# Combine weights of units 23 to 31 taken through memory instead of through one-hot products, with a later first maxima step and the group mask on GpSimd

## The edit

- For units 23 to 31 TensorE no longer makes the one-hot product. At unit 12 it sums the three bf16 parts of all combine weights once for each block (two matmuls with 32 columns of `SEL`, 512 tokens each), ScalarE copies the result to `O`, and SyncE stores it to DRAM as fp32. From there two DMAs for each unit spread its two rows over 64 partitions each, into a ring of three slots `CW`, from which VectorE multiplies. A slot's next load waits for the multiplication three units earlier.
- `HID` has 13 slots instead of 16.
- The three steps of the group mask move from VectorE to GpSimd, between the clearing of `V` 0 to 2 and 3 to 7.
- The maxima of block 0 start at unit 10 instead of 9, with three fills there instead of two; values of block 0, the q and k parts of block 1, the high parts of weight chunk 2 each come one unit later; weight chunk 2 is loaded after the silu of unit 2 instead of unit 0; the copies into `V` are split over two units.

```diff
--- before.py
+++ after.py
...
     GU_SLOTS = 2
...
     UPC = CHUNK * NBLK
-    HID_SLOTS = 16
+    HID_SLOTS = 13
+    SPREAD_SLOTS = 3
+    FIRST_SPREAD = 23
     HH_SLOTS = 4
...
     ATT_AT = {19: 0, 33: 1}
-    PARTS_AT = 7
+    PARTS_AT = 8
     COMBINE_AT = 6
-    HIGH_AT = {0: 1, 4: 2, 9: 3, 13: 4, 17: 5, 21: 6, 25: 7, 28: 8}
+    HIGH_AT = {0: 1, 5: 2, 9: 3, 13: 4, 17: 5, 21: 6, 25: 7, 28: 8}
     FIRST_WEIGHTED = 10
...
     BURST_WEIGHTED = 8
...
-    V_AT = {5: (0, 0), 6: (0, 1), 20: (1, 0), 21: (1, 1)}
-    ROWS_AT = {10: [("c", 0)], 17: [("m", 0)], 31: [("m", 1)]}
-    MAX_FROM = {9: 0, 22: 1}
-    MAX_STEP = 2
+    V_AT = {6: (0, 0), 7: (0, 1), 20: (1, 0), 21: (1, 1)}
+    ROWS_AT = {10: [("c", 0)], 12: [("w", 0)], 17: [("m", 0)], 31: [("m", 1)]}
+    MAX_FROM = {10: 0, 22: 1}
+    MAX_STEPS = ((3, 2, 2, 2, 2, 2), (2, 2, 2, 2, 2, 2, 1))
     QB = 32
...
     MAX_FILLS = -(-NT * H // MAX_HEADS)
-    MAX_AT = {n + i: (b, MAX_STEP * i, min(MAX_STEP * (i + 1), MAX_FILLS))
-              for n, b in MAX_FROM.items() for i in range(-(-MAX_FILLS // MAX_STEP))}
+    MAX_AT = {n + i: (b, sum(MAX_STEPS[b][:i]), sum(MAX_STEPS[b][:i + 1]))
+              for n, b in MAX_FROM.items() for i in range(len(MAX_STEPS[b]))}
+    assert all(sum(steps) == MAX_FILLS for steps in MAX_STEPS)
     beside = {n: [] for n in range(UNITS)}
...
         if n in ROWS_AT:
...
         q_dram = [dram(f"q{b}_dram", [P, NR, TB], bf16) for b in range(NBLK)]
...
         ki_dram = dram("ki_dram", [P, NR, WIN], bf16)
+        cw_dram = dram("cw_dram", [NBLK, E, TB], f32)
         ident = sb("ident", [P, P])
...
         SG = sb("SG", [P, 2, TB])
         HID = sb("HID", [P, HID_SLOTS, TB])
+        CW = sb("CW", [P, SPREAD_SLOTS, TB])
         HH = sb("HH", [P, HH_SLOTS, TB], f32r)
         HL = sb("HL", [P, HH_SLOTS, TB], f32r)
...
         s_nm = sem("max_parts_done")
...
         s_rg = sem("route_group_steps")
+        s_rt = sem("route_groups_taken")
+        s_rm = sem("route_mask_steps")
         s_rw = sem("route_weights_done")
...
         s_cb = sem("combine_broadcast")
+        s_cws = sem("combine_rows_stored")
+        s_cwl = [sem(f"combine_rows_spread{i}") for i in range(SPREAD_SLOTS)]
         s_gr = sem("gate_ready")
         s_sg = sem("silu_done")
...
                     sp.dma_start(QS[M_ROW + a:M_ROW + a + 1, :, :],
                                  MT[a * H:(a + 1) * H, :]).then_inc(s_mr, 16)
+            def spread(n):
+                j, b = divmod(n, NBLK)
+                k = n - FIRST_SPREAD
+                if k >= SPREAD_SLOTS:
+                    sp.wait_ge(s_hid, n - SPREAD_SLOTS + 1)
+                for i in range(2):
+                    e = 2 * j + i
+                    sp.dma_start(CW[i * I:(i + 1) * I, k % SPREAD_SLOTS, :],
+                                 cw_dram[b, e:e + 1, :].broadcast_to([I, TB])).then_inc(s_cwl[k % SPREAD_SLOTS], 16)
             def store(b):
                 sp.wait_ge(s_fa, b + 1)
...
             sp.wait_ge(*filled("x", NBLK - 1))
...
                 sp.dma_start(XR[:, b, :], x_t[b]).then_inc(s_xr, 16)
+            sp.wait_ge(*used("w", 0))
+            sp.dma_start(cw_dram.rearrange("b e t -> (b e) t"), O[0:NBLK * E, :]).then_inc(s_cws, 16)
             max_rows(0)
...
             for s in range(SEQ):
...
                 own = slice(s * L, (s + 1) * L)
...
                 load_stacks(1, s)
+            sp.wait_ge(s_cws, 16)
+            for n in range(FIRST_SPREAD, FIRST_SPREAD + SPREAD_SLOTS + 2):
+                spread(n)
             max_rows(1)
+            for n in range(FIRST_SPREAD + SPREAD_SLOTS + 2, SH * NBLK):
+                spread(n)
             for b in range(NBLK):
                 store(b)
...
                 for i, x, y in ((slice(0, 2), slice(0, 2), slice(2, 4)), (2, 0, 1), (3, 2, 3), (4, 0, 3), (5, 1, 2)):
                     pool.tensor_tensor(pairs[:, :, i], four[:, :, x], four[:, :, y], ALU.add).then_inc(s_rg, 1)
+            def route_group_mask():
+                pool.wait_ge(s_rt, 1)
+                pool.tensor_scalar(GR[:, :, 0:NGRP], GR[:, :, 0:NGRP], TAKEN, None, ALU.is_equal).then_inc(s_rm, 1)
+                pool.wait_ge(s_rm, 1)
+                pool.tensor_tensor(MS[:, :, :].rearrange("p t (g a) -> p t g a", g=NGRP),
+                                   SB_[:, :, :].rearrange("p t (g a) -> p t g a", g=NGRP),
+                                   GR[:, :, 0:NGRP].rearrange("p t (g a) -> p t g a", a=1)
+                                   .broadcast_to([P, NTA, NGRP, E // NGRP]), ALU.mult).then_inc(s_rm, 1)
+                pool.wait_ge(s_rm, 2)
+                pool.tensor_scalar(flat(MS), flat(MS), 0.0, None, ALU.add).then_inc(s_rm, 1)
             def selection():
                 diagonal = [ident[0:3 * E, a * E:(a + 1) * E] for a in range(3)]
...
             weights_low(0)
             key_init_parts()
-            def values_cleared():
-                for u in range(SEQ * NQ):
+            def clear_values(u0, u1):
+                for u in range(u0, u1):
                     pool.memset(V[:, u, :], 0.0).then_inc(s_vz, 1)
+            def values_ones():
                 pool.wait_ge(s_vz, SEQ * NQ)
...
                     d0 = (i * DH + HALF) % (2 * HALF)
...
                 if n in HIGH_AT:
...
                 if n == 0:
-                    values_cleared()
+                    clear_values(0, 3)
+                    route_group_mask()
+                    clear_values(3, SEQ * NQ)
+                    values_ones()
                 if n == COMBINE_AT:
...
                     selection()
...
                                                MRP[:, t, :, :].rearrange("p a e -> p (a e)"), identb[:, :])
                 last.then_inc(s_fr, 1)
+            def combine_sums(b):
+                dst = fill("w", b)
+                pe.wait_ge(s_sel, 3)
+                pe.wait_ge(*used("c", 0))
+                for a in range(NBLK):
+                    last = nc.tensor.matmul(dst[a * E:(a + 1) * E, :], SEL[:, 0:E * I:I],
+                                            CTP[:, a * TB:(a + 1) * TB], start=True, stop=True)
+                last.then_inc(s_fr, 1)
             def combine_broadcast(n):
                 j, b = divmod(n, NBLK)
-                if j == SH:
+                if j == SH or n >= FIRST_SPREAD:
                     return
...
                     pe.wait_ge(s_sel, 3)
...
                         max_scores(use[1], use[2])
...
                         combine_rows(use[1])
+                    elif use[0] == "w":
+                        combine_sums(use[1])
                 casts = list(weighted_at[n])
...
                     scores(ATT_AT[n], 0)
...
                 act.wait_ge(*filled("r", 0))
                 nc.scalar.activation(flat(SC), before_bank["r", 0][:, 0:NTA * E], ACT.Sigmoid).then_inc(s_br, 1)
-            def values(b, s):
-                if b == 0:
+            def values(b, s, half):
+                if b == 0 and half == 0:
                     act.wait_ge(s_vz, SEQ * NQ)
...
                     nc.scalar.activation(diag, VI.rearrange("p (g i d) -> p i g d", g=NG, i=HG), copy)
-                else:
+                elif b > 0:
                     act.wait_ge(s_pv, NU * b)
...
                 earlier, later, whole = slice(0, WIN), slice(WIN, P), slice(0, P)
-                for w, rows, c, tokens in ((0, later, 0, earlier), (1, whole, 0, whole), (2, earlier, 0, later),
-                                           (2, later, 1, earlier), (3, whole, 1, whole)):
+                halves = (((0, later, 0, earlier), (1, whole, 0, whole)),
+                          ((2, earlier, 0, later), (2, later, 1, earlier), (3, whole, 1, whole)))
+                for w, rows, c, tokens in halves[half]:
                     diag = (V[rows, s * NQ + w, :].rearrange("p (i x) -> p i x", x=V_STEP)[:, :, 0:P]
...
                                                 .rearrange("p (g i d) -> p i g d", g=NG, i=HG), copy)
-                last.then_inc(used("v", b, s)[0], 1)
+                if half == 1:
+                    last.then_inc(used("v", b, s)[0], 1)
             def max_rows(b):
...
                 act.wait_ge(*ready("c", b))
...
                                      copy).then_inc(used("c", b)[0], 1)
+            def combine_sums(b):
+                act.wait_ge(*ready("w", b))
+                nc.scalar.activation(O[0:NBLK * E, :], front("w", b)[0:NBLK * E, :],
+                                     copy).then_inc(used("w", b)[0], 1)
             def fill_queries(h0, h1):
...
                     if use[0] == "m":
...
                 silu(n)
-                if n == 0:
+                if n == 2:
                     load_weights(2)
...
                     front_part1(1, 0)
...
                 elif n == PARTS_AT + 1:
...
                     front_part2(1, 1)
+                if n - 1 in V_AT:
+                    values(*V_AT[n - 1], 1)
                 for use in beside[n]:
                     if use[0] == "v":
```

(31 more changed lines are left out.)

## What the kernel has to compute

```python
xn = layernorm(x)                                  # x: 32 x 256 x 128
# attention: 16 heads of 8, a window of 64 keys, the first 63 of them from last_k_init
scores = einsum('blhd,blwhd->blwh', q, k_win) * dh ** -0.5
attention = einsum(softmax(scores), v_win) @ Wo.T
# router: sigmoid scores over 32 experts, 4 of 8 groups kept, 8 experts kept
gmask = sum(one_hot(top_k(group_scores, 4)))
tki = top_k(where(gmask > 0, scores + gate_bias, 0), 8)
combine = weights of the 8 kept experts, over their sum, times 2.5   # tokens x 32, zero elsewhere
# every expert is computed for every token (I = 64)
g, u = silu(h @ w_gate[e]), h @ w_up[e]
routed = sum over e of (g * u * combine[:, e]) @ w_down[e]
out = x + attention + routed + shared
```

## The kernel as it stood

| what | before |
|---|---|
| median of 3 runs | 143.74 us (143.26 to 143.91) |
| the profiled execution's own time | 144.65 us |
| its span, slowest core (core 7; the eight: 140.0 to 142.0) | 142.0 us |
| busy: TensorE / VectorE / ScalarE / GpSimd | 130.7 / 95.8 / 90.9 / 85.8 us |
| TensorE busy in 16 to 25 us, 25 to 32, 32 to 45, 45 to 63 | 7.91 of 9, 5.32 of 7, 10.70 of 13, 18.00 of 18 |
| TensorE busy in 72 to 112 us, 112 to 126, 126 to 142 | 39.60 of 40, 13.31 of 14, 12.72 of 16 |
| granted clock in 16 to 25 us, 25 to 32, 32 to 126 | 0.92, 0.76, 1.00 |
| mean share of the DMA engines in 16 to 25 us, 25 to 32, 32 to 45 | 0.74, 0.75, 1.10 |
| one-hot products `pC` (96x512 bf16), count and median | 32, 390 ns |

### One profiled run, no edit

How to read it: one execution, slowest core, us unless ns; L and a number is a source line. 1 busy time by engine, 2 the same in 40 slices (tenths; PEclk the granted TensorE clock), 3 DMA queues, 4 the chain that set the end, 5 groups by cost and what they waited for, 6 DMA issues and landing times.

```text
span 141.7 us, 4338 instructions; the slowest of 8 cores (140.0 to 142.0 us)
## 1 busy us (share of the span) xinstructions
PE 130.7 (92%) x1744; PEld 98.4 (69%) x1744; DVE 95.8 (68%) x217; ACT 90.9 (64%) x168; POOL 85.8 (61%) x112
## 2 busy tenths in 40 slices
PE   5999987499979999998989999999999998999990
PEld 5988854488757767674767777777776674777770
DVE  4887989965969986456556455577986547437351
ACT  7798755069946535659848797614536458887840
POOL 7867689800898696595764730843745833666630
PEclk9999999658999999999999999999999999999999
DMA  4999994888999810130003672900200000000003
GB/s 106 205 225 217 236 322 134 206 181 149 199 289 249 279 44 0 15 110 0 5 9 116 153 161 65 238 11 5 56 5 0 0 14 5 0 5 5 0 0 148
DMA packets 20848, 14.76 MB, mean 104 GB/s; under 512 B 6751, under 2 KB 18910, under 8 KB 20830
## 3 DMA queue, kind: packets, MB, share of 16 engines
q1 hardware_dynamic: 19822, 11.95, 36.5%
q10 hardware_dynamic: 1008, 2.56, 6.7%
HBM read 9.27 MB, written 3.77 MB: 92 GB/s over the span
## 4 chain that ended last, share of the span: by engine, by line
PE 72%; DVE 6%; DMA 6%; ACT 4%; issue 3%; POOL 3%; SPq 3%; POOLq 0%; ACTq 0%; DVEq 0%
PE pR L686 11%; PE pR L688 10%; PE pR L687 10%; PE pO L686 7%; PE pR L873 6%; PE pC L793 6%; DMA w_raw<-w_experts 6%; PE pO L687 5%; PE pO L688 5%; PE pF L850 5%; PE pF L756 5%; SPq L431 3%; PE pF L736 2%; DVE GR L1219 2%; POOL maskb L618 2%
## 5 line engine op out<-in xcount | busy, mean ns | idle before, releaser
L590 POOL TENSOR_TENSOR HL<-HID,HH 128x512 fp32r<-128x512 f32 x34 | 43.9, 1291 | 36.7 <-ACT HH L1072 36.7
L1064 ACT ACTIVATE SG<-pR 128x512 f32<-128x512 f32 x34 | 20.2, 597 | 34.2 <-PE pR L688 34.1
L686 PE MATMUL pR<-xh,gu_hi 128*128 128x512 f32 x68 | 30.6, 449 | 3.4 <-DVE HID L1268 2.9
L1268 DVE TENSOR_TENSOR HID<-pR,SG 128x512 f32<-128x512 f32 x34 | 23.4, 689 | 10.8 <-PE pR L688 9.4
L1278 DVE TENSOR_TENSOR HID<-HID,pC 128x512 f32<-128x512 f32 x32 | 21.9, 684 | 12.1 <-PE pC L793 12.1
L688 PE MATMUL pR<-xh,gu_lo 128*128 128x512 f32 x68 | 27.5, 405 | 0.0
L687 PE MATMUL pR<-xl,gu_hi 128*128 128x512 f32 x68 | 27.5, 404 | 0.0
L1072 ACT ACTIVATE HH<-HID 128x512 fp32r<-128x512 f32 x34 | 21.4, 628 | 0.0
L1080 ACT ACTIVATE PT<-pF 128x512 f32<-128x512 f32 x32 | 17.6, 597 | 5.4 <-PE pF L850 5.3
L1257 DVE TENSOR_REDUCE NM<-pF 128x5 f32<-128x480 f32 (+1 forms) x26 | 15.8, 644 | 5.3 <-PE pF L756 5.3
L686 PEld LDWEIGHTS pR<-xh,gu_hi 128*128 128x128 f32 x68 | 13.3, 196 | 7.9 <-issue 4.0
(11 more groups left out here) (131 smaller groups left out, 191.1 us busy)
## 6 DMA issues: line engine op xcount, KB each, us to landing
w_raw<-w_experts ACTq DMA_DIRECT2D x6, 384.0 KB, 4.6
QS<-q_dram SPq DMA_DIRECT2D x4, 384.0 KB, 6.7
KS<-k_dram SPq DMA_DIRECT2D x4, 384.0 KB, 8.2
KS<-k_dram SPq DMA_DIRECT2D x4, 288.0 KB, 8.7
k_dram<-KP SPq DMA_DIRECT2D x4, 256.0 KB, 6.4
w_raw<-w_experts SPq DMA_DIRECT2D x2, 384.0 KB, 7.4
KS<-maskb SPq DMA_DIRECT2D x2, 384.0 KB, 6.1
q_dram<-QP SPq DMA_DIRECT2D x2, 384.0 KB, 7.2
```

Source lines behind the costliest of these rows:

```text
L590: pool.tensor_tensor(HL[:, n % HH_SLOTS, :], HID[:, n % HID_SLOTS, :], HH[:, n % HH_SLOTS, :].bitcast(f32), ALU.subtract).then_inc(s_hl, 1)
L686: nc.tensor.matmul(dst, hi, m_hi, start=start, stop=False)
L1064: nc.scalar.activation(silu_at(n), gate_bank(n)[:, :], ACT.Silu).then_inc(s_sg, 1)
L1268: v.tensor_tensor(HID[:, n % HID_SLOTS, :], up_bank(n)[:, :], silu_at(n), ALU.mult).then_inc(s_h1, 1)
```

## Forecast, written ahead of the run

TensorE was taken to bound the kernel, busy 39.6 of 40 us from 72 to 112 us. About 1.1 us from the products plus 1.7 us from the early part made 2.8 us, hence 140.9 us, range 139.1 to 143.0.

## Measured

| | before | after |
|---|---|---|
| median | 143.50 us (142.73 to 143.91, 4 runs) | 147.35 us (146.72 to 149.10, 4 runs) |
| spans of the eight cores in the profiled execution | 140.0 to 142.0 us | 143.4 to 144.6 us |
| TensorE: waits of 2 us and more behind unit 0, core shown | 2.01 us (core 7) | 2.86 and 2.47 us (core 2) |

The account below looks back on a forecast made before the run.

Parts of the forecast that it names:

- The nine one-hot products: Units 23 to 31 on TensorE: nine products go at about 0.235 us each, saving 2.1 us before deductions.
- the two ahead of the first exponentials: Last burst: TensorE already waits 0.42 us for the exponentials, so two removed products there are worth nothing, minus 0.5 us.
- The sums: Two products of the same width come in on TensorE, costing 0.5 us.
- The loads into the ring: Weights' loads have some 3 us each before the product is wanted, so no wait was expected.
- The early part: Mask, later maxima and work moved ahead of the keys' DMA: a gain of 1.7 us in all.
- one more unit of work ahead of the keys: Maxima start one unit later, so six matmuls of 0.23 us move before the DMA's end: 1.4 us gained.
- no more wait for the copy of the transposed combine weights: Transposes of the weights also move ahead of the keys, so the 0.82 us wait for their copy should go.
- the third fill: At the start of block 0's maxima, a third fill at once costs back about 0.5 us for its bank.
- The chain of stores and loads behind the keys: Keys of the first maxima come by DMA only at 37.09 us; this chain was said not to shorten.
- its strongest way to be slower: Slow GpSimd mask delays chunk 2 and routing; TensorE reaches maxima after keys, or idles and lowers the clock: 144.8 us.

Follow-up runs that it names:

- the early part alone: Kernel before plus mask on GpSimd, block 0 maxima from unit 10 with three fills, block 0 values later and split, weight chunk 2 later, 13 `HID` slots: 145.87 us, ratio 1.015.

## Looking back

### Why the prediction was wrong

**The main cause, which the prediction did not contain.** It forecast 140.9 us, and the kernel took 147.35 us. The change also splits ScalarE's copies into `V` over two units, and for token block 1 the second piece of unit 21's values falls behind the weight copies and the silu of unit 22. Those copies give a `pF` bank back, and the maxima of block 1, whose start the change leaves at unit 22, need it at once. TensorE waits 2.47 us there, on every core, and then on most of them runs 128x512 matmuls 0.43 us apart instead of 0.23 us for some 3.5 us: on the slowest core 4.20 us in all between the same two fills. With these copies put back whole the changed kernel took 143.97 us (ratio to before 1.0015, interval 0.997 to 1.006), and the kernel before with this split alone took 148.63 us (ratio 1.035, 1.026 to 1.045). So the loss is that split, shown from both sides. The step of the prediction that failed is this one: it put the split of the copies at nothing, without a reason. It priced the products, the mask and the early steps, and for the stretch from 72 to 112 us it said only that TensorE is busy 39.6 of 40 us; that this holds only as long as ScalarE gives the banks back in time was not weighed.

**The nine one-hot products.** The prediction let a matmul that goes away there save the distance between starts: nine of them 2.1 us, less 0.5 us for the two ahead of the first exponentials, 1.6 us. The mechanism holds, and the gain is a little smaller. From the first fill of maxima in unit 23 to the last product of the output projection the kernel before took 45.38 us (92.31 to 137.69) and the changed one 44.06 us (96.21 to 140.27), 1.32 us less. The ends of the two stretches, before and after:

```profile
137.69 1.03 PE L883 MATMUL pO<-O,WF 128*128 128x384 f32 x4
...
140.27 1.03 PE L939 MATMUL pO<-O,WF 128*128 128x384 f32 x4
```

TensorE's wait ahead of the exponentials did grow as forecast, from 0.42 us to 1.04 us on the slowest core. On six other cores part of this time is a wait for the rows of the maxima (0.29 to 0.85 us), and the sum of the two is again about 1.0 us. The prediction also took TensorE as nearly always busy to the end; in the last 16 us before, it is busy 12.72 us.

**The sums: 0.5 us.** The two products that sum the combine weights, in place of the nine, were under-priced. Their own time fits, but they take a `pF` bank too, and the next fill waits 0.57 us for ScalarE's copy of them. With the ring and the sums alone the kernel took 143.52 us against 143.97 us (ratio 0.997, 0.994 to 1.001), 0.45 us less and within the uncertainty of nothing, where the prediction has 1.1 us.

**The loads into the ring.** The prediction expected no wait for them. That is wrong in the word and right in effect. In the kernel with the ring alone VectorE idled 3.6 us in all for them on the slowest core, and no wait of TensorE for a down product stands in its rows.

**The early part.** The prediction had a gain of 1.7 us for it: one more unit of work ahead of the keys (1.4 us), no more wait for the copy of the transposed combine weights (0.8 us), less 0.5 us for the third fill. This failed: alone the early part took 145.87 us, ratio 1.015 (1.007 to 1.022), although in the profiled executions the middle of its cores' spans (140.5 us) is close to that of the kernel before (140.35 us). What ends later is the slowest core, at 142.8 us on average over its four executions, against 141.4 us before. Four things went otherwise.

The keys were not what set the start. The wait of 1.49 us for them stands on the slowest core alone; the other seven of the kernel before wait for the keys 0.2 us or not at all, and six of them began the maxima at 35.0 to 35.5 us. There TensorE's own arrival set the start, and moving a unit ahead of it hides nothing.

The chain of stores and loads behind the keys, which the prediction took as fixed, got longer. On three of these six cores (1, 2 and 5) TensorE waited for the keys until 36.9 to 37.4 us with the early part alone. The load of weight chunk 2 starts there at 19 us instead of 15 us, beside the stores of the keys; that this delays them was not tried by itself.

The copy of the transposed combine weights did not get out of the way. Their bank is emptied by ScalarE behind a queue of other copies, and with the mask on VectorE that copy ended at 40.4 us and kept TensorE waiting 3.03 us in unit 10; in the changed kernel three cores wait 1.8 to 3.0 us for it. Making that one copy on VectorE took the ratio from 1.019 to 1.001.

And the clock had no term in the sum. Before, it is low behind the wait of about 2 us that the mask on VectorE causes, with 0.57 to 0.76 on all eight cores from 25 to 32 us; with the mask on GpSimd it is 1.00 there on all eight. That gain was not forecast, and the idle before the maxima (up to 3.5 us at a time) spent it again: with the early part alone five cores have 0.62 to 0.81 from 37 to 46 us. The three that stayed at 1.00 end at 138.3 to 139.1 us, on average 1.6 us below the 140.35 us in the middle of before's cores. That this is near the forecast of 1.7 us is luck: these cores are rid of the low clock from 25 to 32 us that all of before's have, and that gain was in no term.

The prediction named a fall of the clock behind idle before the maxima of block 0 as its strongest way to be slower, with 144.8 us, and put 0.07 on slower. That fall came, but it is not what made the kernel slower: with the copies of block 1 whole the fall is still there (0.68 to 0.97 from 37 to 46 us) and the time is that of before. The parts also do not add up. The early part alone costs 1.9 us and the ring alone gains 0.45 us, yet both together, with these copies whole, took 143.97 us, the same as before; where the other 1.4 us went stays open.

**The clock.** Behind waits of TensorE of 2.47 us and of 3.50 us the starts of 128x512 matmuls lie 0.43 us apart, and 0.23 us later on, which is 1.2 and 2.4 GHz; behind the wait of 1.10 us, with the copy of the combine weights made by VectorE, they stay 0.23 us apart. The Trainium skill ("TensorE: Matmul & The Clock Gate", section "What's actually happening") says that a gate lets half of the pulses through when the array has been idle, and all of them once it is busy again; by that rule a long wait costs more than its length, and the trace agrees: 4.20 us for a wait of 2.47 us. It is not every time: behind the same wait of 2.47 us one core in eight kept the full clock, in one execution each of the changed kernel and of the kernel with the split alone. Between the two fills these cores took 6.19 us where the slowest core of the changed kernel took 7.73 us, so the low clock costs 1.54 us behind this wait.

### What to carry to other kernels

When two banks go round between an engine that fills them and several that empty them, every reordering in an emptying engine's program is a change of the filler's critical path, even if the emptier is busy only 64% of the time. For each bank ask which use comes next and what stands in the emptier's queue ahead of the release. A wait read on the slowest core may be that core's own: look at all eight before a sum is built on it. And an idle stretch of TensorE should be priced with the half clock behind it, where the rows show that such a wait brought it down.

### What the hardware showed that was not expected

VectorE's multiplication by `CW` takes as long as that by the bank `pC` (0.68 us against 0.69) when GpSimd rests, and up to 1.78 us when it works. The costliest groups of the page after that answer to it, then two single instructions on VectorE's timeline, then one on GpSimd's:

```profile
L1345 DVE TENSOR_TENSOR HID<-HID,pC 128x512 f32<-128x512 f32 x23 | 15.7, 684 | 7.5 <-PE pC L849 7.5
...
L1345 DVE TENSOR_TENSOR HID<-HID,CW 128x512 f32<-128x512 f32 x9 | 11.5, 1293 | 1.9 <-DMA CW<-cw_dram 1.9
```

```profile
118.83 1.68 DVE L1345 TENSOR_TENSOR HID<-HID,CW 128x512 f32<-128x512 f32 x1
...
121.04 0.68 DVE L1345 TENSOR_TENSOR HID<-HID,CW 128x512 f32<-128x512 f32 x1
```

```profile
118.67 1.30 POOL L630 TENSOR_TENSOR HL<-HID,HH 128x512 fp32r<-128x512 f32 x1 [0.75 <-ACT HH L1138]
```

The first multiplication starts 0.16 us after the start of a GpSimd instruction that runs until 119.97 us, and itself ends 0.54 us behind it; the second runs where GpSimd rests (its next instruction starts at 122.14 us). The Trainium skill ("SBUF — State Buffer", section "Who interferes with whom") says that a VectorE instruction with two SBUF inputs contends with a GpSimd instruction that reads SBUF. The trace agrees, with 1.29 us as the mean of nine against 0.68 us. It did not hold TensorE up: no wait for a down product stands in its rows.

The first step of the group mask, which took 2.13 us on VectorE, took 0.41 us on GpSimd. On VectorE it began at 22.71 us and ended at 24.84 us; GpSimd's eight clearings of `V` ran from 20.79 to 24.79 us in the same trace, and in the kernel with the early part alone and the mask on VectorE it ran from 22.34 to 24.47 us beside clearings that ended at 24.42 us. Twice it ended 0.05 us behind them, which fits a step that was held up and not a slow one. That it was held up by them was not tried by itself.
